# Second cross attention: four exponentials ahead of the values' copy, one turn behind the second scores

### Which function is being tuned?

```
q, k, v = split_heads(x @ Wq), split_heads(x @ Wk), split_heads(x @ Wv)
q, k = q * cos + rotate_half(q) * sin, k * cos + rotate_half(k) * sin
w = softmax(q @ k.T / sqrt(8) + attention_mask)
attn_output = w @ v
a_k, a_v = split_heads(context @ Wk), split_heads(context @ Wv)        # 257 rows
a_scores = tanh(gate) * softmax(q @ a_k.T / sqrt(8))
attn_output = attn_output + a_scores @ a_v
x = x + attn_output @ Wo
```

### What does the change do?

In `scalar` the copy of the values moves from between the second and third exponential of the first half to behind the fourth. In `tensor` the turn of half 1 into `a_ps`, with its two waits, moves from ahead of the second scores to behind them, ahead of the next keys. No instruction is added or removed.

```diff
@@ tensor, slot @@
                 last.then_inc(self_full, 1)
+            if at.live(1):
+                pe.wait_ge(exp_done, at.count(1, T, 4))
+                scores(at, 1)
+            if at.live():
                 pe.wait_ge(turn_read[0][1], at.count(0))
                 pe.wait_ge(v_ready, at.count(1))
                 turn(a_ps, 1, 1)
-            if at.live(1):
-                pe.wait_ge(exp_done, at.count(1, T, 4))
-                scores(at, 1)
             if at.live(2) and at.live(1):
                 wait_item(at)
@@ scalar, slot @@
             if at.live(1):
-                exps(at, 0, range(0, 2))
+                exps(at, 0, range(4))
                 act.wait_ge(v_full, at.count(1))
                 act.activation(v[at.b(1) % 2][:, :, :], a_ps[:, :].rearrange("p (r d) -> p r d", r=2), ACT.Copy).then_inc(v_ready, 1)
-                exps(at, 0, range(2, 4))
```

### What does the profiler show before the change?

The page is one execution under the profiler, slowest core; times in us unless marked ns, Lnnn a source line. Parts: engine busy times, 40 slices in busy tenths (PEclk is TensorE's granted clock), DMA queues, the critical chain, the costliest instruction groups (busy, mean ns, idle before and its releaser), DMA issues.

```text
span 3471.0 us, 92386 instructions
## 1 busy us (share of the span) xinstructions
PE 3391.7 (98%) x29689; PEld 2485.9 (72%) x29698; DVE 2429.9 (70%) x7409; ACT 1968.9 (57%) x5935; POOL 1634.5 (47%) x3197
## 2 busy tenths in 40 slices
PE   9999999999899999999999999999999999999999
PEld 7777777777666777777777777777775656666655
DVE  5667777777777547888888888888877844444443
ACT  5777777777566546767676766776765511111111
POOL 4666666666566445555555556556545500000000
PEclk9999999999999999999999999999999999999999
DMA  3111111111211231111111111111126620000000
GB/s 95 52 55 54 53 52 52 54 54 52 70 41 60 80 110 52 46 41 47 46 42 44 46 44 45 45 44 43 43 70 150 164 87 18 18 18 21 21 22 9
DMA packets 280323, 187.59 MB, mean 54 GB/s; under 512 B 117165, under 2 KB 277125, under 8 KB 280213
## 3 DMA queue, kind: packets, MB, share of 16 engines
q1 hardware_dynamic: 279925, 185.75, 18.8%
q10 hardware_dynamic: 288, 0.40, 0.1%
HBM read 145.61 MB, written 36.21 MB: 52 GB/s over the span
## 4 chain that ended last, share of the span: by engine, by line
PE 49%; DVE 7%; ACT 3%; issue 2%; DMA 1%; SPq 0%; DVEq 0%; ACTq 0%; POOL 0%; POOLq 0%
PE bank_e L2528 13%; PE bank_e L2505 6%; PE b_ps_a L952 5%; PE a_ps_a L994 5%; PE s_ps_a L959 4%; PE out_ps_a L1073 3%; PE c_ps_a L963 2%; ACT probs_a L1094 2%; PE a_ps_a L963 2%; DVE neg_max_a L1186 2%; PE b_ps_a L1006 2%; PE out_ps_a L1060 1%; PE m_ps_r L2123 1%; DVE qk_cos_a L1260 1%; PE b_ps_a L1019 1%
## 5 line engine op out<-in xcount | busy, mean ns | idle before, releaser
L1094 ACT ACTIVATE probs_a<-s_ps_a,neg_max_a 128x257 f32<-128x257 f32 x1024 | 474.8, 475 | 358.6 <-DVE neg_max_a L1186 358.6
L1137 POOL TENSOR_SCALAR probs_a<-probs_a,gated_a 128x256 f32<-128x256 f32 x1024 | 497.4, 504 | 285.7 <-DVE gated_a L1194 285.7
L1186 DVE TENSOR_REDUCE neg_max_a<-s_ps_a 128x1 f32<-128x257 f32 x1024 | 361.0, 414 | 0.0
L2554 ACT ACTIVATE gate_e<-bank_e 128x512 f32<-128x512 f32 x128 | 76.4, 597 | 493.1 <-PE bank_e L2528 493.0
L518 POOL TENSOR_SCALAR probs_i<-probs_i,inv_sum_i 128x256 f32<-128x256 f32 x512 | 261.8, 524 | 100.0 <-DVE inv_sum_i L669 98.8
L2671 DVE TENSOR_TENSOR hidden_e<-gate_e,bank_e 128x512 f32<-128x512 f32 x128 | 87.3, 687 | 292.5 <-PE bank_e L2528 291.0
L2486 POOL TENSOR_TENSOR inv_std_e<-var_eps_e,half_e 128x4 f32<-128x4 f32 x8 | 8.1, 1010 | 567.4 <-DVE var_eps_e L2568 567.4
L502 ACT ACTIVATE probs_i<-s_ps_i,neg_max_i 128x257 f32<-128x257 f32 x512 | 235.8, 473 | 54.1 <-DVE neg_max_i L744 53.0
L365 PE MATMUL a_ps_i<-w_k_i,ctx_t_i 128*128 128x256 f32 x1024 | 253.6, 391 | 4.9 <-issue 4.9
L994 PE MATMUL a_ps_a<-w_v_a,ctx_t_a 128*128 128x256 f32 x1024 | 256.9, 394 | 0.0
L952 PE MATMUL b_ps_a<-ctx_t_a,w_qk_a 128*128 128x256 f32 x1016 | 253.3, 392 | 0.0
(11 more groups left out here) (365 smaller groups left out, 8008.0 us busy)
## 6 DMA issues: line engine op xcount, KB each, us to landing
ctx_t_i<-in_ctx_t SPq DMA_DIRECT2D x128, 256.0 KB, 2.7
ctx_t_a<-in_ctx_t SPq DMA_DIRECT2D x128, 256.0 KB, 2.7
mask_a<-in_L_xattn_mask SPq DMA_DIRECT2D x512, 4.0 KB, 1.5
v_bd_a<-v_self_a SPq DMA_DIRECT2D x512, 8.0 KB, 1.8
x_tok_i<-in_x SPq DMA_DIRECT2D x32, 128.0 KB, 2.0
x_res_i<-in_x SPq DMA_DIRECT2D x32, 128.0 KB, 2.4
x_after<-y_tok_i SPq DMA_DIRECT2D x32, 128.0 KB, 1.9
x_tok_d<-x_after SPq DMA_DIRECT2D x32, 128.0 KB, 2.2
```

The lines of the kernel that those rows point to most:

```text
L1094: act.activation(probs[:, t, :], s_ps[:, g, 0:K], ACT.Exp, bias=neg_max[:, t:t + 1], accum_out=row_sum[:, t:t + 1]).then_inc(exp_done, 1)
L1137: pool.tensor_scalar(probs[:, t, 0:2 * P], probs[:, t, 0:2 * P], gated[:, t:t + 1], 1.0, ALU.mult, ALU.mult).then_inc(probs_ready, 1)
L1186: dve.tensor_reduce(neg_max[:, 4 * f + g:4 * f + g + 1], s_ps[:, g, 0:K], AX.X, ALU.max, negate=True).then_inc(max_ready, 1)
```

### How long did it take before?

| what | value |
| --- | --- |
| time, median of 3 | 3474.04 us |
| time of the profiled execution | 3472.93 us |
| its span in the profile | 3471.0 us |
| TensorE matmul (PE), busy | 3391.7 us (98%) |
| VectorE (DVE), busy | 2429.9 us (70%) |
| ScalarE (ACT), busy | 1968.9 us (57%) |
| GpSimd (POOL), busy | 1634.5 us (47%) |
| granted TensorE clock, share of full speed | 0.993 |

### Faster or slower?

The kernel needs nearly the same time, 0.28% less.

The changed kernel takes 3465.3 us (median of 10 runs, 3460.51 to 3467.42), the kernel before 3474.17 us beside it (10 runs): 8.9 us less (0.26%), with a ratio of 0.9972, 95% interval 0.9964 to 0.998. The forecast was 3472 us, with faster by over 0.2% at 0.17. The direction came out as forecast; the gain was about four times the 2 us forecast.

The account below looks back on a forecast made before the run. TensorE, busy 99.30 of 100 us, was taken to bound the layer. Two of four slots per chunk gaining 0.03 us, 64 x 0.03 us over 32 chunks, is 2 us: 3472 us, 3465 to 3479 in 8 of 10 cases.

Parts of the forecast that it names:

- The shorter waits that the prediction was about: TensorE idles for the last exponential before the second scores; moving the values' copy behind the exponentials lets those scores start earlier.
- TensorE bounds the layer and only its idle time can be won.: TensorE is busy 99.30 of 100 us; the change takes no work from it, so only idle time can be won.
- The scores in the third slot would start 0.3 us after TensorE was ready, at about 2021.75, 0.57 us behind the self transposes.: Second scores: TensorE ready at about 2021.5, scores at about 2021.75, still waiting 0.2 to 0.3 us.
- The turn would start 0.70 us behind the scores, with the values' copy just ready.: The moved turn would start at 2022.45, 0.70 us after the scores; the values' copy ends at about 2022.3.
- The turn issues in some 0.43 us, and the keys take what they took.: On TensorE behind the second scores: the turn takes some 0.43 us, keys start at about 2022.9; no change in their duration counted.
- in the other slots the order costs nothing: In two of a chunk's four slots TensorE has more work ahead of the scores, so the new order costs nothing.
- The sum of the prediction: In the slot shown, the steps on TensorE put the keys' start at about 2022.9 instead of 2022.96.
- Two slots a chunk gain 0.03 to 0.1 us, counted as 0.03.: Two of four slots per chunk win 0.03 to 0.1 us each; 64 x 0.03 us over 32 chunks is 2 us.
- GpSimd's scaling starts 0.3 to 0.5 us earlier.: GpSimd's scaling and the second exponentials start 0.3 to 0.5 us earlier, behind a TensorE with no more idle time to give.
- VectorE's copy of the keys ends the second slot, and the change doesn't bring it forward.: The slot before the one shown ends on VectorE's copy of the keys, which the change doesn't bring forward.
- The strongest way to slower: Turn between scores and keys pays 0.1 us for tile shape or copy in 128 slots: 13 us, 3487 us; slower by over 0.2%: 0.14.

### Why was the prediction wrong in size?

The kernel went from 3474.17 to 3465.3 us, 8.9 us less, and no single cause carries all of it. The largest is on TensorE and isn't a wait: behind the four score matmuls of 32 rows the next group's first weight load is in the open, 0.10 us if the next keys come there and 0.055 us if the turn does. With the turn between, a slot is 0.045 us shorter even where nothing waited (3.28 us from the self transposes, the pair of transposes ahead of the scores, to the next turn into `c_ps` before, 3.23 after). The layer has 32 chunks of four slots. The first and the fourth slot of a chunk cash the 0.045 us in, 2.9 us together; this is what the prediction had at nothing. The second and the third don't, as another engine ends them. The shorter waits that the prediction was about gave 0.089 us in the first slot and 0.017 in the third, 3.4 us. VectorE's shorter product in the second slot gave some 0.05 us a chunk, 1.7 us.

With the whole change in the second and fourth slot only, where TensorE had no wait ahead of the scores, a chunk was 0.10 us shorter (the kernel 4.3 us faster, ratio 0.9978 to 0.9996): about half of it is the load order, in the fourth slot, and half VectorE's product, in the second.

- **TensorE bounds the layer and only its idle time can be won.** Half wrong. It is the bound (99.30 and 99.25 us busy of 100), but busy isn't work: the record of the keys' first matmul behind the scores was 0.48 us where the others' is 0.38, and the 0.10 us is the load that it waits for. Such a share can be won by order alone.
- **The scores in the third slot would start 0.3 us after TensorE was ready, at about 2021.75, 0.57 us behind the self transposes.** Right: 0.59 us.
- **The turn would start 0.70 us behind the scores, with the values' copy just ready.** Right: 0.70 us in every slot, and no wait for the copy.
- **The turn issues in some 0.43 us, and the keys take what they took.** This is the step that failed, and with it "in the other slots the order costs nothing". The turn took 0.49 us and the keys 1.73 us in place of 1.83 (1.82 in the third slot, where the turn behind them waited). The sum of the prediction ended at the keys' start, expected 0.06 us earlier. It came 0.01 us later, measured from the self transposes, and the saving stands behind it, at the next turn's start. The rows for it lay in the trace before: the weight loads idle 0.39 us ahead of the keys, and their first load starts with the first matmul, not ahead of it.
- **Two slots a chunk gain 0.03 to 0.1 us, counted as 0.03.** The low end was taken without a reason, and the slots aren't alike. The first gained 0.133 us: 0.045 by the load, 0.045 by a shorter wait for the exponentials, and 0.044 because TensorE no longer came to the turn into `c_ps` ahead of GpSimd's scaling. The third gained only 0.017 us, and nothing of it by the load: there that turn is released by GpSimd in both kernels. TensorE and GpSimd in the third slot, before:

```profile
2022.82 1.84 POOL L1137 TENSOR_SCALAR probs_a<-probs_a,gated_a 128x256 f32<-128x256 f32 x4 [1.85 <-DVE gated_a L1194]
...
2024.81 0.63 PE L963 MATMUL c_ps_a<-const_a,probs_a 128*128 128x128 f32 x4
```

  and after:

```profile
2016.47 1.84 POOL L1137 TENSOR_SCALAR probs_a<-probs_a,gated_a 128x256 f32<-128x256 f32 x4 [1.82 <-DVE gated_a L1194]
...
2018.45 0.63 PE L963 MATMUL c_ps_a<-const_a,probs_a 128*128 128x128 f32 x4
```

  The turn starts 0.15 us after the last of the four scaled tiles in both. What TensorE saved ahead of it went into a longer wait, 0.117 us for 0.043.
- **GpSimd's scaling starts 0.3 to 0.5 us earlier.** Right in the first slot (0.48 us, from the self transposes) and the second (0.51 us), wrong in the third (0.017 us) and the fourth (not at all). In the third slot VectorE copies the turned queries first (2015.30 for 0.68 us) and takes the reciprocal behind it, so that GpSimd started 1.03 us behind the scores where it had been 0.56.
- **VectorE's copy of the keys ends the second slot, and the change doesn't bring it forward.** The first part is right, as with the turn moved alone that slot gained nothing (5.846 us to the next scores, for 5.835). The second is wrong by 0.05 us, which came through GpSimd: with ScalarE's half alone in that slot it took 5.78 us, and with both halves 5.77. The timelines show how. In the kernel before, GpSimd scales one tile from 2012.56 and the cosines' product starts at 2012.70:

```profile
2012.56 0.48 POOL L1137 TENSOR_SCALAR probs_a<-probs_a,gated_a 128x256 f32<-128x256 f32 x1
...
2013.02 1.16 POOL L1137 TENSOR_SCALAR probs_a<-probs_a,gated_a 128x256 f32<-128x256 f32 x1
...
2012.70 0.88 DVE L1260 TENSOR_TENSOR qk_cos_a<-qk_raw_a,const_a 128x512 f32<-128x512 f32 x1
```

  In the kernel after, the tile is from 2006.23 and the product from 2006.43:

```profile
2006.23 0.48 POOL L1137 TENSOR_SCALAR probs_a<-probs_a,gated_a 128x256 f32<-128x256 f32 x1
...
2006.43 0.82 DVE L1260 TENSOR_TENSOR qk_cos_a<-qk_raw_a,const_a 128x512 f32<-128x512 f32 x1
```

  GpSimd's tile had 0.34 us left when the product came (2013.04 less 2012.70) and has 0.28 us left now (2006.71 less 2006.43). The product is 0.06 us shorter by just that, and VectorE's copy of the keys comes 4.13 us behind the product's start (2010.56) where it came 4.19 us behind it (2016.89). In both kernels the next tile takes 1.16 us in place of 0.48. What the change did was to move GpSimd's start, and so how much was left of the tile. That it was a gain is luck, as the prediction had no such term: with the change in the first and third slot only, 0.35 us was left, the product took 0.886 us, and the second slot was 0.013 us longer than before. The Trainium skill, "SBUF — State Buffer", section "SBUF: two separate sides", has this as a lock: a VectorE instruction with two SBUF inputs and a GpSimd instruction that reads SBUF share a pair of ports, whichever starts first has it for the whole instruction and the other blocks. The trace agrees for the product: in the kernel before, the kernel after and the six others that were run, it ended 0.53 to 0.54 us after the GpSimd tile that was running when it came.

- **The strongest way to slower, 0.1 us a slot for a change of tile shape or the wait for the copy.** It didn't come. The turn behind the scores pays 0.055 us for its first load, but the keys had paid 0.10 us for theirs.
- **Neither half does it alone.** The prediction moved both halves together and priced neither alone. With only ScalarE's half the kernel was 39.4 us slower, since the turn, ahead of the scores, waited for the later copy. With only TensorE's half it was 18.3 us slower, since the wait for the last exponential lost its filling (0.69 us of idle in the third slot).

What stays open: that the first load behind matmuls of 32 rows is exposed is shown by starts and by three arrangements (the keys, four transposes or one transpose behind the scores), but why the hardware doesn't load ahead there isn't. The load's share is seen alone in the fourth slot; in the first it is worked out from starts. The three parts per chunk (0.09 us of load order, 0.106 of waits, 0.05 of GpSimd's shift) add up to 0.25 us of the 0.26, and 32 chunks of 0.26 us are 8.3 us of the 8.9.

### What carries over to other kernels?

On a TensorE that is busy all the time, compare starts from group to group, up to the start of the first group that stands where it stood, and not busy shares or the start of the next one. Look for the weight loads that start together with their matmul: behind small-row matmuls put the group whose single weight load is cheapest, and cost a reordering as the loads that it hides less those that it bares. Then ask of each stretch which engine releases the next work: where it is another, as GpSimd in the third slot here, what TensorE saves turns into waiting. Move a copy and the work that waits for it together; each half of this change alone cost 18 to 39 us.

### What did the runs show of the hardware that I had not expected?

- Behind four concurrent score matmuls of 32 rows (their starts are 7 ns apart), the next weight load idled 0.39 us and then stood in the open: 0.10 us of the 0.190 us record of a load for an f32 matmul, 0.055 us of the 0.141 us record of a load for an f32 transpose.
- A GpSimd scaling of 0.48 us took 1.16 us when two-input products of VectorE came in between, and a product that came in the middle of such a scaling was longer by what was left of it (0.88 us with 0.34 left, 0.82 with 0.28).
- After a wait TensorE's turn of four transposes took 0.557 us to the scores in place of 0.530. Its first weight load began 0.03 us ahead of its first matmul (2002.02 and 2002.05, with ScalarE's half alone), where in a running turn it is 0.11 us ahead.
